# One of five one-hot tiles of each slice is built by GpSimd instead of VectorE

**Trace summary.** How to read it: one execution, slowest core, us unless ns; L and a number is a source line. 1 busy time by engine, 2 the same in 40 slices (tenths; PEclk the granted TensorE clock), 3 DMA queues, 4 the chain that set the end, 5 groups by cost and what they waited for, 6 DMA issues and landing times.

```text
span 2231.5 us, 36160 instructions
## 1 busy us (share of the span) xinstructions
PE 1649.7 (74%) x12304; PEld 1165.0 (52%) x12304; DVE 1693.5 (76%) x4581; ACT 440.8 (20%) x1031; POOL 1001.2 (45%) x918
## 2 busy tenths in 40 slices
PE   0007777878679758999999983773899999997275
PEld 0004565656579634666666662451566666666143
DVE  3968999999590488877887865587888887885467
ACT  3014555555300100111111110120011111111011
POOL 1910000000041036777777776404777777777640
PEclk9997888888899979999999996886999999998687
DMA  3111222222245135666666654214666666664320
GB/s 77 41 47 64 106 107 107 101 110 95 89 155 176 45 129 186 219 211 219 227 206 221 212 177 149 65 36 145 214 213 218 218 215 220 215 233 150 126 94 27
DMA packets 122102, 327.25 MB, mean 147 GB/s; under 512 B 23323, under 2 KB 75884, under 8 KB 121594
## 3 DMA queue, kind: packets, MB, share of 16 engines
q1 hardware_dynamic: 68954, 159.45, 20.7%
q10 hardware_dynamic: 23152, 104.77, 13.0%
q0 software_dynamic: 29872, 61.49, 9.7%
HBM read 172.51 MB, written 153.12 MB: 146 GB/s over the span
## 4 chain that ended last, share of the span: by engine, by line
DVE 32%; POOL 23%; PE 22%; issue 11%; DMA 8%; SPq 2%; ACT 1%; DVEq 0%; ACTq 0%; POOLq 0%; PEld 0%
POOL scanned L993 22%; DVE scanned L1571 8%; PE ps L1062 8%; PE ps L1156 4%; DMA scanned<-table,rest_idx 4%; DVE scanned L1955 3%; PE ps L1085 3%; DVE scanned L1951 3%; PE ps L1210 2%; DMA A<-counts 2%; PE ps L1263 2%; DVE scanned L1567 2%; DVE big L1433 1%; DVE accs L1921 1%; DVE S L1551 1%
## 5 line engine op out<-in xcount | busy, mean ns | idle before, releaser
L993 POOL DMA_INDIRECT scanned<-table,rest_idx x784 | 847.7, 1081 | 530.4 <-issue 333.6
L1062 PE MATMUL ps<-big,A 125*128 125x128 bf16 (+1 forms) x7500 | 693.5, 251 | 22.4 <-DMA A<-counts 14.6
L1062 PEld LDWEIGHTS ps<-big,A 125*128 125x128 bf16 x7500 | 599.1, 101 | 124.9 <-ACT A L695 20.9
L1156 PE MATMUL ps<-S,big 126*128 126x500 bf16 (+3 forms) x2100 | 460.9, 373 | 162.1 <-DVE accs L1903 106.8
L1156 PEld LDWEIGHTS ps<-S,big 126*128 126x128 bf16 (+1 forms) x2100 | 201.1, 103 | 370.3 <-DVE accs L1903 118.7
L1951 DVE SCALAR_TENSOR_TENSOR scanned<-scanned,rest_neg 128x128 f32<-128x128 f32 x784 | 270.3, 345 | 135.5 <-DMA scanned<-table,rest_idx 134.6
L1955 DVE SCALAR_TENSOR_TENSOR scanned<-scanned,rest_neg 128x128 f32<-128x128 f32 x784 | 269.7, 344 | 0.0
L1085 PE MATMUL ps<-scanned 128*128 128x400 bf16 (+3 forms) x1000 | 201.6, 342 | 85.9 <-DVE scanned L1571 83.4
L1571 DVE TENSOR_SCALAR scanned<-scanned 128x175 bf16<-128x175 f16 (+4 forms) x1000 | 259.7, 328 | 0.0
L1010 POOL IOTA Y<- 128x784 int32 x1 | 0.8, 781 | 495.9 <-DVEq L1759 495.9
L1903 DVE TENSOR_TENSOR accs<-accs,ps 128x1000 f32<-128x1000 f32 (+1 forms) x154 | 166.3, 1080 | 71.4 <-PE ps L1156 69.9
(11 more groups left out here) (327 smaller groups left out, 1473.1 us busy)
## 6 DMA issues: line engine op xcount, KB each, us to landing
rest_history<-scanned SPq DMA_DIRECT2D x112, 896.0 KB, 4.2
A<-counts ACTq DMA_DIRECT2D x75, 800.0 KB
S<-picks SPq DMA_DIRECT2D x60, 640.0 KB
picks<-S ACTq DMA_DIRECT2D x25, 800.0 KB, 3.3
counts<-A ACTq DMA_DIRECT2D x25, 800.0 KB, 3.3
scanned<-table,rest_idx POOLq DMA_INDIRECT x784
scanned<-records SPq DMA_DIRECT2D x208, 7.5 KB
table<-Y SPq DMA_DIRECT2D x10, 320.0 KB, 2.5
```

The source lines that it names most:

```text
L993: nc.gpsimd.indirect_dma_start(out=rows[:, w, s, :], out_offset=None, in_=tables[1 + l], in_offset=bass.IndirectOffsetOnAxis(ap=rest_idx[: ...
L1062: m = nc.tensor.matmul(acc[:, bank, 0:width], A[0:NB, slot, a, :], XS[0:NB, a, c, 0:width], start=a == 0 and c == 0, stop=a == NT - 1 and ...
L1156: m = nc.tensor.matmul(ps[:, bank + h, 0:len(blocks) * NB], XS[0:rows, a, c, 0:F], pick[0:rows, n % RING, 0:len(blocks), a % PART, 0:NB], ...
```

**Timings so far.**

- median of 3 runs: 2241.32 us (2238.98 to 2242.57)
- profiled execution: 2233.35 us, span 2231.5 us
- VectorE busy, whole span: 1693.5 us (76%)
- TensorE busy, whole span: 1649.7 us (74%)
- GpSimd busy, whole span: 1001.2 us (45%)
- 300 to 400 us: TensorE, VectorE, ScalarE, GpSimd busy: 78.29, 92.33, 52.19, 0.00 us
- 300 to 400 us: granted TensorE clock: 0.85

**Task.**

```python
# x 3125x128, src and dst: 100000 edges, dst sorted
summed = segment_sum(x[src], dst)                 # _sage_conv, twice
mean = summed / max(deg, 1)
x @ W_self + mean @ W_neigh + b
...
h = xi[dst] + xj[src] + b_pre                     # _pna_conv, twice
mean, mean_sq = segment_sum(h, dst) / degc, segment_sum(h * h, dst) / degc
mx, mn = segment_max(h, dst), segment_min(h, dst)
out = concat([x, agg, agg * amp, agg * att]) @ W_post + b_post
return out @ W_lin + b_lin
...
x = layernorm(x + sage(x)); x = layernorm(x + pna(x))
```

**Modification.** GpSimd runs a loop of its own over the 25 blocks and 8 slices and makes the one-hot of the last tile (codes 12x25 to 16x25, 100 columns). VectorE makes the other four. TensorE waits for both, and VectorE also waits for GpSimd's last one-hot of a block before it overwrites the codes.

```diff
--- before.py
+++ after.py
@@ -352,6 +352,7 @@
         win_turned = sem("win_turned")
         windows_read = sem("windows_read")
         onehots = sem("onehots")
+        last_onehots = sem("last_onehots")
         pool_opened = sem("pool_opened")
         tallied = sem("tallied")
         counted = sem("counted")
@@ -1004,6 +1005,18 @@
                         gather_all(EXTREME_RUN[g - 2], extremes_landed, tables[g - 1])
                     gather_all(SUM_RUN[g], general.landed, tables[max(g - 1, 0)])
 
+            pool.sem_inc(last_onehots, 1)
+            pool.wait_ge(parts_ready, 1)
+            c0, c1 = (e * NT for e in SPAN[WT - 1])
+            with pool.Fori(0, NT) as b:
+                pool.wait_ge(windows_read, b * 3 + 7)
+                for j in range(PER_BLOCK):
+                    pool.wait_ge(tallied, b * PER_BLOCK + (j + 1))
+                    pool.sem_inc(pool_opened, 1)
+                    nc.gpsimd.tensor_scalar(hot_c[:, (j % 2) * WT + WT - 1, c0:c1], iota_c[:, c0:c1],
+                                            codes[:, j, WT - 1:WT], heavy[:, j, WT - 1:WT],
+                                            ALU.is_equal, ALU.mult).then_inc(last_onehots, 1)
+
             general_sums(0)
 
             pool.wait_ge(rest_open, 1)
@@ -1078,6 +1091,7 @@
                     if j == PER_BLOCK // 2:
                         turn_windows(b + 1, 1 - slot)
                     pe.wait_ge(onehots, b * PER_BLOCK + (j + 2))
+                    pe.wait_ge(last_onehots, b * PER_BLOCK + (j + 2))
                     pe.wait_ge(counted, b * PER_BLOCK + (j + 1))
                     for t in range(WT):
                         h = (j % 2) * WT + t
@@ -1554,6 +1568,7 @@
             def make_block(b, slot, first=False):
                 dve.wait_ge(win_turned, b + 2)
                 dve.wait_ge(onehots, b * PER_BLOCK + 1)
+                dve.wait_ge(last_onehots, b * PER_BLOCK + 1)
 
                 v.tensor_tensor(codes, win_jt[:, slot, 0], slice_base[:, bass.ds(b * PER_BLOCK, PER_BLOCK)]
                                 .unsqueeze(2).to_broadcast([P, PER_BLOCK, WT]), ALU.subtract)\
@@ -1566,7 +1581,7 @@
                     dve.wait_ge(tallied, b * PER_BLOCK + (j + 1))
                     v.tensor_tensor(hot_s[:, j % 2, 0:NB], iota_s[:, 0:NB],
                                     lows[:, j, :].unsqueeze(1).to_broadcast([P, NB, WT]), ALU.is_equal)
-                    for t in range(WT):
+                    for t in range(WT - 1):
                         c0, c1 = (e * NT for e in SPAN[t])
                         m = v.tensor_scalar(hot_c[:, (j % 2) * WT + t, c0:c1], iota_c[:, c0:c1], codes[:, j, t:t + 1],
                                             heavy[:, j, t:t + 1], ALU.is_equal, ALU.mult)
```

**Predicted.** VectorE was taken to bound the edge-count stage: 52 us removed, 56 us back if the engines take turns, up to 30 us for waits and hand-over, giving 2250 us, range 2203 to 2290 us.

**Effect.** Change in run time: -2.5%.

The changed kernel takes 2184.33 us (median of 9 runs, 2172.9 to 2194.42), and the kernel before, run beside it, 2240.69 us (10 runs, 2232.7 to 2245.56). The ratio is 0.9753, with a 95% interval of 0.973 to 0.9777: 56 us faster. The profiled execution took 2173.36 us, its span is 2171.5 us.

What follows compares the result with a forecast made beforehand.

Steps and rivals of the forecast that it cites:

- case for full overlap: Edge-count stage: GpSimd and VectorE operations overlap, VectorE's slice shrinks by 0.2 us, kernel about 2203 us; faster given 0.36.
- the limit and where it lies: Edge-count stage, 200 slices: VectorE is the tightest engine, so nearly all of the 52 us removed is on the path.
- turn-taking: Edge-count stage: GpSimd and VectorE exclude each other, so 200 x 0.28 = 56 us come back; held likelier, slower 0.50.
- waits and hand-over: Edge-count stage: two waits and a hand-over per slice, 0 to 0.15 us each, add up to 30 us.
- GpSimd's own length: GpSimd's added 128x100 operation per slice, sized from a 282 ns row for 128x128, finishing well inside 1.6 us.
- the work removed: One 100-column one-hot per slice leaves VectorE, counted by its spacing: 200 x 0.26 = 52 us.
- The 40 us that I set as the most: Edge-count stage: first slices of a block, where VectorE waits for TensorE, return nothing, so some 40 us at most.
- the sum: Edge-count stage: 56 us back for turns against 52 us removed, up to 30 us on top; predicted kernel time 2250 us.

**Why the prediction was wrong.**

The prediction was 2250 us (2203 to 2290), with slower as the likeliest outcome (0.50), on the ground that the two engines would take turns. The kernel took 2184.3 us where it had taken 2240.7 us: 56 us faster, and 19 us below even the forecast's case for full overlap.

**The cause of the gain.** The stage that builds the edge counts, 200 slices one after another, is set by VectorE, and the change takes one of its operations, a one-hot row of 100 columns, away in each of 200 slices, while GpSimd does it beside VectorE at almost no cost to the others. The stage, from its first compare to its last, fell from 403.5 to 345.0 us, and the rest of the kernel stayed within 2 us. (In the profiles of the four other kernels that rest was 1668.5 to 1674.1 us and not 1654.5 to 1656.2 us, so it repeats only within some 20 us; the stage is the firmer measure.) With that one-hot built by nobody, neither by VectorE nor by GpSimd, the kernel took 2184.6 us and the stage 345.1 us, the same as with GpSimd. So the gain is what VectorE no longer does and what follows from that.

**Right: the limit and where it lies.** The forecast named VectorE as the tightest engine of the stage and put nearly all of its work there on the path. It held: TensorE still waits 68.8 us for VectorE's one-hots after the change, and no wait of it is put down to GpSimd.

**The step that failed: turn-taking.** I charged VectorE with 0.28 us a slice for GpSimd's operation, 56 us in all, and up to 30 us more for waits and hand-over. It measured 1 to 2 us. With GpSimd doing the same operation 200 times beside all five of VectorE's, VectorE's compare took 546 ns (549 before), its 1000 one-hots 259.8 us (259.7), and the stage 1.1 us more. Against the kernel in which nobody makes the last one-hot, VectorE's time outside its waits for TensorE is 2.0 us longer in the changed kernel (334.1 against 332.1 us). The contention is real but nearly all of it falls on GpSimd: its operation takes 0.70 us with VectorE idle, 1.08 us on the mean in that run, and 1.18 us in the changed kernel. That mean is less than the 1.46 us or more of a slice. 24 of the 200 take about 2.18 us, longer than a slice, and still no wait of TensorE is put down to GpSimd; that two alternating buffers of one-hots hide them is my reading of it, and no run here has one buffer.

By the Trainium skill, page "SBUF — State Buffer", section "Who interferes with whom", where the two engines contend, whoever issues first holds the shared ports for the whole instruction and the other is blocked. That GpSimd's operation took 1.57 us across a 1.04 us operation of VectorE agrees in that one engine was held up and the other not. The order doesn't agree, as far as records show it: GpSimd's record began 0.42 us before VectorE's (399.19 against 399.61), as in 23 of 25 blocks, and still it was GpSimd's that grew. When within its record GpSimd first took the ports, no trace here shows.

**Mis-sized: GpSimd's own length.** I took 282 ns from a select of 128x128. The 128x100 one-hot takes 0.70 us alone. With turns taken in full this would have meant 140 us more (200 x 0.70), which makes it the plainer how little was charged to VectorE.

**Mis-sized: the work removed.** I counted 52 us from a spacing of 0.26 us between one-hots, which is 259.7 us over 1000. That busy time counts the end of the last one-hot of a slice, which overlaps the compare behind it, and it is a mean over five widths, of which the one removed is the narrowest. In the trace before, the next operation follows it after 0.22 us. Four one-hots take 1.08 us where five took 1.30, and VectorE's time outside its waits for TensorE fell by 39.7 us with GpSimd and by 41.7 us with nobody in its place. The 40 us that I set as the most is thus near the size of this part, but by luck: it was 52 us less the slices that I took to return nothing.

**The second step that failed: TensorE's clock, which the sum left out.** I said that the slices in which VectorE waits for TensorE would return nothing, and so set 40 us as the most. They returned 18.8 us more. Of the 29.7 us of those waits, all but 3.4 us went once TensorE was kept from its low clock of 1.2 GHz: in the blocks read it waited for VectorE in the first slices, the granted clock fell to 0.50, and a slice's five tally matmuls then took 1.47 us, not 0.84, on into the late slices, where it has more to do and VectorE came to wait for it. With a shorter slice on VectorE, TensorE waited less for it (68.8 us, 83.4 before), and the clock stayed higher: 0.85 before, 0.98 after, from 300 to 400 us. With VectorE's work left as it was and only filler matmuls, whose result nobody reads, added to TensorE's gaps, the clock stayed at 1.00, VectorE's waits fell to 3.4 us, and the kernel took 2218.2 us, 22 us less than before. With the same filler in the changed kernel, where it had little left to give, the time was 2186.4 us. So the 58.5 us of the stage are 39.7 us of VectorE's work and 18.8 us of waits for a slow TensorE. That split rests on one profile of each kernel; the two filler runs bear it out within some 7 us: with the fillers on both sides the change is worth 33.2 us of the stage, 38.0 us of it in VectorE's work less 4.8 us more of waits.

**The sum itself.** Taking turns adds 4 to 34 us by its own terms (56 less 52, and up to 30), 2245 to 2275 us, so 2250 follows from it; nothing in it gives 2290. The overlap case takes 0.2 us from each of 200 slices, which is 2201 us, where I wrote about 2203.

**What stays open.** Why VectorE hardly paid. Its operations follow each other with hardly a gap, and GpSimd's are held up; whether it would pay beside a longer GpSimd operation, or one that starts while VectorE is idle, was not tried.

**What to carry to other kernels.**

When one engine sets a stage, moving a small operation of it to an idle engine can be worth the spacing of that operation (here 0.20 us a slice, where its record says 0.30), if the idle engine keeps up with the contention counted against it, here 1.18 us on the mean within a slice of 1.46 us or more. When no row shows who would pay for turns, a kernel in which the idle engine does the work beside the busy one and nobody reads it will tell: look whose records grow. And read the granted clock of the stage: where TensorE is at its low clock because it waits for the engine that you relieve, the relief can give back the waits for TensorE too (18.8 us here), and where it can't be relieved, filler matmuls in the gaps can be worth it (22 us here).

**What the hardware showed that I had not expected.**

- GpSimd's 128x100 one-hot, which reads half-precision columns and writes bf16, takes 0.70 us with nothing beside it, and VectorE's record of the same form 303 ns.
- Beside a VectorE that hardly pauses it takes 1.08 to 1.18 us on the mean, and 1.57 us (beside five one-hots a slice) or 2.18 us (in the changed kernel) where it meets the 1.04 us operation; VectorE's compare stays within 3 ns of its mean length without it, and 2 us is the most that VectorE paid in the whole stage.
- One-hots of VectorE in a row start 0.22 to 0.26 us apart, though their records say 0.30 to 0.35 us.
- More matmuls made the kernel faster: with 75 filler groups of five (3 slices in each of 25 blocks) it took 22 us less.
